# Counting clamped edges inside the edge loop instead of the attention loop

**Trace summary.** How to read it: one execution, slowest core, us unless ns; L and a number is a source line. 1 busy time by engine, 2 the same in 40 slices (tenths; PEclk the granted TensorE clock), 3 DMA queues, 4 the chain that set the end, 5 groups by cost and what they waited for, 6 DMA issues and landing times.

```text
span 5000.8 us, 50670 instructions
## 1 busy us (share of the span) xinstructions
PE 3228.8 (65%) x13966; PEld 1526.3 (31%) x13966; DVE 3053.0 (61%) x4159; ACT 1585.3 (32%) x3109; POOL 1345.2 (27%) x1152
## 2 busy tenths in 40 slices
PE   1857667575674833332783066766728999998479
PEld 0211121121111211111673044544504555554222
DVE  2857667575675846656999855555515665666432
ACT  0635445363453622222552034334302222220000
POOL 0000000000000002222773031121076888888400
PEclk9878788787887866666997566665669999999767
DMA  6140322404223210001784010010011111111122
GB/s 204 18 114 31 84 76 38 114 0 114 76 38 101 80 39 29 29 34 42 231 266 138 4 36 25 30 35 22 18 24 27 29 31 33 29 27 8 44 76 84
DMA packets 243831, 309.99 MB, mean 62 GB/s; under 512 B 52020, under 2 KB 183156, under 8 KB 242168
## 3 DMA queue, kind: packets, MB, share of 16 engines
q1 hardware_dynamic: 214008, 287.84, 19.5%
q0 software_dynamic: 29696, 20.97, 2.9%
HBM read 162.02 MB, written 146.67 MB: 62 GB/s over the span
## 4 chain that ended last, share of the span: by engine, by line
PE 44%; DVE 22%; issue 13%; POOL 8%; DMA 4%; SPq 4%; ACT 3%; another core or an unknown queue 2%; DVEq 0%; POOLq 0%; ACTq 0%
PE banks L1114 7%; POOL arena L780 7%; PE banks L837 5%; PE banks L848 5%; PE banks L857 4%; DMA parts_dram<-arena 2%; DVE work L1470 2%; PE banks L992 2%; DVE arena L1581 2%; PE banks L1170 2%; PE banks L1160 2%; PE banks L1105 1%; PE banks L1054 1%; PE banks L1099 1%
## 5 line engine op out<-in xcount | busy, mean ns | idle before, releaser
L1114 PE MATMUL banks<-arena 128*128 128x512 f32 (+1 forms) x1920 | 743.6, 529 | 110.8 <-issue 93.8
L1898 DVE TENSOR_TENSOR arena<-arena 128x1280 f32<-128x1280 f32 x320 | 471.7, 1491 | 346.7 <-PE banks L1114 261.7
L729 POOL COPY arena<-arena 128x16 int32 x8 | 1.6, 196 | 2184.5 <-DVE arena L1624 2184.5
L1114 PEld LDWEIGHTS banks<-arena 128*128 128x128 f32 x1920 | 370.1, 193 | 554.1 <-issue 531.7
L837 PE MATMUL banks<-arena 96*128 96x512 bf16 x1024 | 322.5, 426 | 315.6 <-DMA arena<-parts_dram 210.2
L1487 DVE TENSOR_TENSOR arena<-banks,arena 128x512 f32<-128x512 f32 x512 | 318.1, 684 | 262.0 <-DMA parts_dram<-arena 146.0
L780 POOL DMA_INDIRECT arena<-dst_dram,edges_now x336 | 412.5, 1228 | 102.4 <-issue 102.4
L1208 ACT ACTIVATE arena<-arena 128x512 f32<-128x512 f32 x512 | 299.5, 625 | 438.5 <-DVE arena L1487 438.5
L780 POOL DMA_INDIRECT arena<-src_dram,edges_now x336 | 407.6, 1213 | 99.5 <-issue 98.1
L1703 DVE TENSOR_TENSOR keys<-keys 128x1024 f32<-128x1024 f32 x264 | 376.2, 1486 | 2.3
L1487 DVE TENSOR_TENSOR keys<-banks,arena 128x512 f32<-128x512 f32 x512 | 317.7, 683 | 37.8 <-PE banks L837 35.2
(11 more groups left out here) (358 smaller groups left out, 5943.3 us busy)
## 6 DMA issues: line engine op xcount, KB each, us to landing
sorted_dram<-zeros SPq DMA_DIRECT2D x8, 8192.0 KB, 27.3
arena<-in_w SPq DMA_DIRECT2D x150, 384.0 KB, 4.4
arena<-parts_dram SPq DMA_DIRECT2D x192, 128.0 KB, 6.0
experts_dram<-keys SPq DMA_DIRECT2D x64, 256.0 KB
keys<-experts_dram SPq DMA_DIRECT2D x8, 2048.0 KB, 8.6
parts_dram<-arena SPq DMA_DIRECT2D x16, 768.0 KB, 7.4
slot_out_dram<-arena SPq DMA_DIRECT2D x40, 256.0 KB, 3.7
arena<-sorted_dram SPq DMA_DIRECT2D x150, 64.0 KB, 3.8
```

The source lines that it names most:

```text
L1114: last = pe.matmul(banks[:, bank, 0:part.shape[1]], ohl[:, s, t, :], part, start=False, stop=False, skip_group_check=True)
L1898: dve.tensor_tensor(rh[:, t % RH], oha[:, s, t:t + 1, :].broadcast_to([P, VALS, NB]), vals[:, s, t, :].unsqueeze(2).broadcast_to([P, VALS, ...
```

**Old kernel.**

| | us |
|---|---|
| time, median of 3 | 4974.67 |
| lowest to highest | 4973.29 to 5005.05 |
| time of the profiled execution | 5002.74 |
| its span in the profile | 5000.8 |
| TensorE busy in the span | 3228.8 |
| VectorE busy in the span | 3053.0 |
| ScalarE busy in the span | 1585.3 |
| GpSimd busy in the span | 1345.2 |
| mean granted TensorE clock | 0.773 |

**Reference program.**

```python
# L3_ffn, M = 8192 nodes; the indices are drawn from 0 .. 32767
h = (x_flat @ W_gat).reshape(M, HEADS, NUM_EXPERTS)
loops = jnp.arange(M, dtype=edge_index.dtype)
src = jnp.concatenate([edge_index[0], loops])
dst = jnp.concatenate([edge_index[1], loops])
a_src = (h * att_src).sum(-1)
a_dst = (h * att_dst).sum(-1)
e = jax.nn.leaky_relu(a_src[src] + a_dst[dst], negative_slope=0.2)
e_max = jax.ops.segment_max(e, dst, num_segments=M)
ee = jnp.exp(e - e_max[dst])
denom = jax.ops.segment_sum(ee, dst, num_segments=M)
alpha = ee / (denom[dst] + 1e-16)
msg = h[src] * alpha[:, :, None]
agg = jax.ops.segment_sum(msg, dst, num_segments=M).reshape(M, HEADS * NUM_EXPERTS) + b_gat
# ... layer norm, top 2 of 4, softmax -> w
for ei in range(NUM_EXPERTS):
    g = jnp.where(topk_i == ei, w, 0.0).sum(-1)
    hh = jax.nn.gelu(x @ W1[ei] + b1[ei], approximate=False)
    out = out + g[..., None] * (hh @ W2[ei] + b2[ei])
```

**Patch.** The nine chunks of an image leave the attention loop, with the groups, the two takings of the sums and the semaphore for them. The same 72 chunks are counted in the eight turns of the edge loop, nine a turn, behind columns 2, 5, 8, 11, 15, 18, 21, 24 and 28 of the 32; they are summed in the PSUM bank that the third loop used already, with the same 16-bit tables. The third loop is left as it was. The split of the keys for these chunks moves from ahead of the attention loop to just ahead of the edge loop, and its 16-bit result into two other buffers. Turns of plain columns without experts have a counter of their own (`vecD`).

```diff
--- before.py
+++ after.py
@@ -64,8 +64,8 @@
 CHUNK = 16
 AHEAD = 2
 TURNS = 16
-COUNT_GROUP, COUNT_GROUPS = 3, 3
-COUNT_CHUNKS = COUNT_GROUP * COUNT_GROUPS
+COUNT_GROUP, COUNT_CHUNKS = 3, 9
+COUNT_AT = [3 * j + 2 + j // 4 for j in range(COUNT_CHUNKS)]
 COUNTED = IMAGES * COUNT_CHUNKS
 REST = -(-(COLS // CHUNK - COUNTED) // TURNS)
 assert TURNS * TURNS * CHUNK == COLS and TURNS // AHEAD == IMAGES
@@ -80,7 +80,7 @@
 EXP_RANGE = 85.0
 ROUND = 12582912.0
 QMAX = 127.0
-VEC1, VEC2, VECB, VECC, VECF = 55, 30, 4, 22, 41
+VEC1, VEC2, VECB, VECC, VECF = 55, 30, 4, 22, 32
 
 
 def float_of_bits(bits):
@@ -354,7 +354,7 @@
         scattered = sem("scattered")
         cnt_spread = sem("cnt_spread")
         cnt_scattered = sem("cnt_scattered")
-        cnt_taken = sem("cnt_taken")
+        vecD = sem("vecD")
         acc_done = sem("acc_done")
         node_step = sem("node_step")
         vecB = sem("vecB")
@@ -465,7 +465,7 @@
         count_parts = L2["count_ring"].bitcast(BF16)\
             .rearrange("p (s n t) -> p s n t", s=COUNT_GROUP + 1, t=CHUNK)
         count_low, count_high = count_parts[:, :, 0:P, :], count_parts[:, :, P:P + NB, :]
-        key_parts = keys[1][:, 0:COUNTED * CHUNK].bitcast(BF16).rearrange("p (s n) -> p s n", s=2)
+        key_parts = [t[:, 0:COUNTED * CHUNK // 2].bitcast(BF16) for t in (x, xc)]
         key_ints = keys[1][:, COUNTED * CHUNK:3 * COUNTED * CHUNK].bitcast(I32).rearrange("p (s n) -> p s n", s=2)
         node_counts = sb("node_counts", [P, NB])
         x_pair, xn_pair = (x, xc), (xn, sq)
@@ -986,19 +986,7 @@
                 down(n, groups * SLOT_GROUP - (SLOT_GROUP - n))
 
 
-            def count_chunk(r, at, bank, start, stop):
-                pe.wait_ge(cnt_spread, at + 1)
-                for t in range(CHUNK):
-                    last = pe.matmul(banks[:, bank, 0:NB], count_low[:, r, :, t], count_high[:, r, :, t],
-                                     start=start and t == 0, stop=stop and t == CHUNK - 1, skip_group_check=True)
-                last.then_inc(cnt_scattered, 1)
-
             with pe.Fori(0, IMAGES) as b:
-                def count_group(n):
-                    for r in range(COUNT_GROUP):
-                        count_chunk(r, b * COUNT_CHUNKS + (n * COUNT_GROUP + r), 6 if n else 7,
-                                    r == 0 and n < 2, r == COUNT_GROUP - 1 and n != 1)
-
                 def layer_norm(k):
                     pe.wait_ge(ln_src, b * 2 + (IMAGES + k - 1))
                     for h in range(HALVES):
@@ -1016,12 +1004,9 @@
                     if k % 4 == 3:
                         last.then_inc(made_turned, 1)
                 layer_norm(2)
-                count_group(0)
                 pe.wait_ge(rolled, b * 2 + 2)
                 for s in range(2):
                     for h in range(HALVES):
-                        if s and h:
-                            pe.wait_ge(cnt_taken, b * 2 + 1)
                         pe.matmul(banks[:, 4 + 2 * s + h, :], wqkv[:, s * P:(s + 1) * P], L2["xr"][:, halves(h)],
                                   start=True, stop=True).then_inc(wqk_mm, 1)
                 for h in range(HALVES):
@@ -1063,9 +1048,7 @@
                     pe.wait_ge(pv_copied, b * 2 + (h + 1))
                     pe.matmul(banks[:, h, :], wout[:], xs[:, h, :], start=True, stop=True).then_inc(wout_mm, 1)
 
-                count_group(1)
                 layer_norm(3)
-                count_group(2)
                 pe.wait_ge(ln_done, norm_halves(b, 3) + 2)
                 for k in range(BLOCKS):
                     last = pe.matmul(banks[:, 4, k * GF:(k + 1) * GF], xn[:, k * P:(k + 1) * P], wgat[:],
@@ -1086,6 +1069,13 @@
                     last.then_inc(scattered, RH)
             pe.wait_ge(cnt_step, 3)
             plain, valid = (pe.value_load(counts_int[0:1, n:n + 1], min_val=0, max_val=COLS) for n in range(2))
+
+            def count_chunk(r, at):
+                pe.wait_ge(cnt_spread, at + 1)
+                for t in range(CHUNK):
+                    last = pe.matmul(banks[:, 3, 0:NB], count_low[:, r, :, t], count_high[:, r, :, t],
+                                     start=False, stop=False, skip_group_check=True)
+                last.then_inc(cnt_scattered, 1)
 
             def expert_part(n, b, s):
 
@@ -1121,6 +1111,9 @@
                     for n in range(AHEAD * CHUNK):
                         edge_column(n, pair * 2 + s)
                         expert_part(n, pair * 2 + s, s)
+                        if n in COUNT_AT:
+                            j = COUNT_AT.index(n)
+                            count_chunk(j % COUNT_GROUP, (pair * 2 + s) * COUNT_CHUNKS + j)
             with pe.Fori(0, TURNS - 1) as outer:
                 with pe.If((outer + 1) * (TURNS * CHUNK) < plain):
                     with pe.Fori(0, TURNS // AHEAD) as inner:
@@ -1133,7 +1126,7 @@
                     with pe.Fori(0, TURNS) as inner:
                         c = outer * TURNS + inner
                         with pe.If((COUNTED + c) * CHUNK < valid):
-                            count_chunk(COUNT_GROUP - 1, COUNTED + c, 3, False, False)
+                            count_chunk(COUNT_GROUP - 1, COUNTED + c)
             for n in range(4):
                 last = pe.matmul(banks[:, n, :], zeros16[:, 0:P], zeros16[:], start=False, stop=True,
                                  skip_group_check=True)
@@ -1546,13 +1539,11 @@
                 .then_inc(bias_made, 1)
             dve.wait_ge(bias_made, 1)
 
-            def layer_norm(b, k, x=x, beside=None):
+            def layer_norm(b, k, x=x):
                 for h in range(HALVES):
                     dve.wait_ge(ln_mean, norm_halves(b, k) + (h + 1))
                     dve.tensor_tensor(xc[:, halves(h)], x[:, halves(h)], banks[:, h, :], ALU.subtract)\
                         .then_inc(ln_centered, 1)
-                if beside:
-                    beside()
                 dve.wait_ge(ln_centered, norm_halves(b, k) + 2)
                 for h in range(HALVES):
                     dve.wait_ge(ln_rstd, norm_halves(b, k) + (h + 1))
@@ -1734,15 +1725,12 @@
                         go(last)
                 return last
 
-            counted = slice(0, COUNTED * CHUNK)
-            go(split_keys(key_ints, counted, go))
-            go(dve.tensor_copy(key_parts, key_ints))
             tables = (count_low[:, COUNT_GROUP], count_high[:, COUNT_GROUP])
             go(dve.tensor_copy(tables[0], iota128.unsqueeze(2).broadcast_to([P, P, CHUNK])))
             go(dve.tensor_scalar(tables[1], iota64.unsqueeze(2).broadcast_to([P, NB, CHUNK]), float(NB), None, ALU.add))
             go(dve.memset(node_counts[:], 0.0))
 
-            def spread_chunk(r, at, low, high):
+            def spread_chunk(r, at, low, high, go):
 
                 dve.wait_ge(cnt_scattered, at + 1)
                 for n, (out, key) in enumerate(((count_low[:, r], low), (count_high[:, r], high))):
@@ -1754,17 +1742,6 @@
 
             with dve.Fori(0, IMAGES) as b:
                 go = Chain(dve, vecF, b, VECF)
-
-                def spread_group(n):
-                    for r in range(COUNT_GROUP):
-                        j = n * COUNT_GROUP + r
-                        low, high = (key_parts[:, s, bass.ds(b * (COUNT_CHUNKS * CHUNK) + j * CHUNK, CHUNK)] for s in range(2))
-                        spread_chunk(r, b * COUNT_CHUNKS + j, low, high)
-
-                def take_counts(bank, n):
-                    dve.wait_ge(cnt_scattered, b * COUNT_CHUNKS + ((n + 1) * COUNT_GROUP + COUNT_GROUP))
-                    dve.tensor_tensor(node_counts[:], node_counts[:], banks[:, bank, 0:NB], ALU.add).then_inc(cnt_taken, 1)
-                    dve.wait_ge(cnt_taken, b * 2 + (2 if n else 1))
 
                 dve.wait_ge(x2_in, b * 16 + (16 * IMAGES + 16))
                 dve.wait_ge(made_in, b * (16 * PAIRS) + 16 * PAIRS)
@@ -1782,8 +1759,7 @@
                 dve.wait_ge(ln_src, b * 2 + (IMAGES + 1))
 
 
-                layer_norm(b, 2, beside=lambda: spread_group(0))
-                take_counts(7, 0)
+                layer_norm(b, 2)
                 for h in range(HALVES):
                     dve.wait_ge(wv_mm, b * 2 + (h + 1))
                     dve.tensor_tensor(v2[:, 4 * h:4 * h + 4, :], banks[:, h, :].rearrange("p (k n) -> p k n", k=4),
@@ -1811,7 +1787,6 @@
                     if k + 1 < BLOCKS:
                         softmax_in(k + 1)
                     softmax_out(k)
-                spread_group(1)
                 for h, (dst, src) in enumerate(((slice(SHIFT, SHIFT + HALF), slice(0, HALF)),
                                                 (slice(SHIFT + HALF, L), slice(0, HALF - SHIFT)),
                                                 (slice(0, SHIFT), slice(HALF - SHIFT, HALF)))):
@@ -1824,8 +1799,7 @@
                 dve.wait_ge(ln_src, b * 2 + (IMAGES + 2))
 
 
-                layer_norm(b, 3, beside=lambda: spread_group(2))
-                take_counts(6, 2)
+                layer_norm(b, 3)
```

(26 more changed lines are left out.)

**Predicted.** TensorE was taken to set the pace in the edge loop, busy all 100 us of a stretch. 4974.7 + 141 - 40 = 5076 us; the forecast was 5074 us, range 5025 to 5108, slower by over 1% at 86%.

**Effect.** The edit cost 1.4% of the run time.

| | us |
|---|---|
| before, median | 4978.26 |
| after, median | 5047.88 (5037.93 to 5072.02) |
| ratio after to before | 1.0136, 95% interval 1.0106 to 1.0167 |
| span of the profiled execution | 5064.0 (before 5000.8) |
| mean granted TensorE clock | 0.783 (before 0.773) |

The medians are of ten executions of each kernel. The change costs 70 us, 1.4%. The forecast was 5074 us with a range of 5025 to 5108.

A forecast was written before the change was run, and what follows sets the result against it.

The forecast's parts named there:

- The term of 141 us: Edge loop: 1152 count products added to TensorE at 0.122 us each, 141 us, about 18 us a turn.
- fully exposed in the edge loop: Edge loop: TensorE is busy all 100 us of a stretch, so all 141 us of added products lengthen the path.
- The term of -40 us: Attention loop: removing the count groups saves 7 us an image, less about 2 for the clock: 5 x 8 = 40 us.
- 7 us an image: Attention loop: 4.6 us before the last normalisation, perhaps 0.4 from VectorE, 1.5 at the gate products, under 1 from the first group.
- the fear for the clock: Attention loop: with TensorE idle more, projections may get the lower clock for longer, costing about 2 us an image.
- The strongest way to no loss: At steady 2.4 GHz products take 65 ns, adding 75 us; attention loop returns 58 us: 4992 us; within 1% given 10%.
- Moving the split of the keys: Ahead of the edge loop: the split moves under the wait for the first gathers and costs nothing.

The follow-up runs named there:

- products at 61 ns: Kernel after, with only the 64 moving columns of a count product read side by side, weights still 32 bytes apart (wrong counts): 4991.83 us, ratio to before 1.0008.
- products at 117 ns: Kernel after, with only the 128 weight columns of a count product read side by side, moving columns still 32 bytes apart (wrong counts): 4995.16 us, ratio to before 0.9991.

**Why the prediction was right, and where it missed.**

**Main cause.** The kernel became 70 us slower (5047.88 against 4978.26) because 1152 count products of 123 ns each moved from the attention loop, where TensorE waits for other engines, into the turns of the edge loop with expert products (the expert turns), where it is busy all the time. Taking the counting out of the edge loop, all else equal, brought 4920 us and shortened the expert turns from 981.5 to 839.8 us: 141.7 us, and 1152 x 0.123 is 141.7. With a quarter of the products they were 29 us longer than with none, with all of VectorE's comparisons in place.

**The term of 141 us.** The prediction took 122 ns a product, from a stretch of the attention loop where the granted clock was 0.85, and put 141 us on TensorE's path in the expert turns. It measured 141.9 us there. The step that a product does not halve at 2.4 GHz was right, and the kernel before shows it within one group of 48 products, in the middle of which the clock falls. They take 5.95 us from 3044.53 to 3050.48, 124 ns each, and in a stretch of 2.40 us at either level 22 of them are at work.

```profile
3044.60:3047.00 2.40, 2.40 (x22) 2.40 (x20) 1.21 (x3) 0.00 (x0) 0.00 (x0) 1.00 0.00 0
3048.00:3050.40 2.40, 2.40 (x22) 2.40 (x21) 0.00 (x0) 0.00 (x0) 0.00 (x0) 0.50 0.00 0
```

(The columns are the stretch, us, busy us and instructions of TensorE, its weight load, VectorE, ScalarE and GpSimd, the granted clock, DMA share, GB/s.) The prediction's own figure came from a looser place: the 49 of its window are products at work in it, one of them a gate product, and not products started in it. The 48 count products up to that gate product take 6.03 us (3056.91 to 3062.94), 126 ns each with a wait of 0.2 us in it.

The runs show what the price rests on: the operands lie 32 bytes apart. With both read side by side (and so with wrong counts) a product takes 29 ns at the same granted clock of 1.00, 16 of them 0.47 us instead of 1.96; that kernel takes 4944.9 us, faster than before (ratio 0.9932, 0.9898 to 0.9966), though part of that may be the shorter halts at the start of its expert turns that its trace shows. The price is that of reading, which fits that the clock does not touch it. This fits the Trainium skill, SBUF — State Buffer, Door 1: The DMA port swizzle, which says that SBUF is read in lines of 16 bytes and that each step to a new line costs extra; here every element is a new line. No run here tried other steps than 32 bytes and 2.

**The step that failed: "fully exposed in the edge loop".** It is exposed in the expert turns, but 22 us come back in the two plain turns behind them, from 194.0 to 172.0 us, a term that the sum did not have. The kernel before was at a second limit already, the gathers: GpSimd starts two for each column, with indices that VectorE makes ready for 16 columns at a time. GpSimd was busy 80 us in 100, which I read as slack; with 0.30 us between gathers it never stopped. Its waits in the edge loop of the kernel before, with those of VectorE for gathers:

```profile
DVE arena L1879 <- DMA arena<-dst_dram,edges_now: 48.8, 4, 17.3
...
POOL pool_spare L715 <- DVE edges_now L1863: 29.8, 1, 29.8
```

After:

```profile
POOL pool_spare L715 <- DVE edges_now L1837: 126.9, 16, 36.7
...
DVE arena L1853 <- DMA arena<-dst_dram,edges_now: 28.2, 2, 17.1
```

Before, GpSimd waited once for indices (29.8 us, at the end of the first halts) and never again, while VectorE waited for gathers four times in the plain turns, 48.8 us. After, GpSimd waited 16 times, 126.9 us, 36.7 of it at those halts, and VectorE only twice, 28.2 us. The timelines near the end of the expert turns show the same: before, a batch of gathers (L715 is its start) begins 23.4 us after its indices were ready (L1862),

```profile
4461.91 0.18 DVE L1862 TENSOR_SCALAR edges_now<-keys 128x16 int32 x1 [0.16 <-DVE arena L1889]
...
4485.35 0.97 POOL L715 TENSOR_TENSOR pool_spare<-pool_spare 128x1 f32<-128x1 f32 x1
```

after, 0.5 us (L1836).

```profile
4485.69 0.17 DVE L1836 TENSOR_SCALAR edges_now<-keys 128x16 int32 x1 [0.16 <-DVE arena L1863]
...
4486.24 0.19 POOL L715 TENSOR_TENSOR pool_spare<-pool_spare 128x1 f32<-128x1 f32 x1 [5.95 <-DVE edges_now L1837]
```

So before the change the gathers lagged by 23 us near the end of the expert turns, and the plain turns paid for it. The lag grew step by step: from 3788 us on, fourteen batches took 696.6 us, 49.8 each, where TensorE, at 3.01 us a column, let VectorE make the next indices ready every 48.1. After the change the batches start 57.0 us apart, which is TensorE's time for 16 columns and four or five chunks, and the gathers keep up.

The next table has the edge loop of every kernel (us). Its last column is TensorE's idle time at the start of the expert turns, in the first or second of which TensorE, VectorE and ScalarE halt for 20 us and more at a time. The cause of these halts is open, also why they add up to 53 to 61 us in six kernels and to 7 or 9 in two.

| | expert turns | plain turns | stage | idle at the start |
|---|---|---|---|---|
| products at 29 ns | 821.2 | 207.3 | 1028.5 | 7 |
| no counting, additions on GpSimd | 819.1 | 214.7 | 1033.8 | 9 |
| before | 839.6 | 194.0 | 1033.6 | 61 |
| no counting | 839.8 | 188.2 | 1028.0 | 56 |
| a quarter of the products | 868.4 | 173.4 | 1041.8 | 53 |
| products at 61 ns | 919.9 | 173.0 | 1092.9 | 57 |
| products at 117 ns | 974.4 | 170.2 | 1144.6 | 53 |
| after, products at 123 ns | 981.5 | 172.0 | 1153.5 | 55 |

With expert turns of 868 us or more, what follows them takes 170 to 173 us, and each further microsecond is paid in full. With shorter ones the plain turns take longer, and the whole stage stays at 1028 to 1034 us: there the gathers set the end. The row of 29 ns is no proof that TensorE's 34 us of products are free: the kernel with a quarter of the products has the same 34 us and the same comparisons, but 53 us of idle time at the start, and takes 1041.8 us, 14 more than without counting.

**What paces the gathers.** In the kernel before, a gather that meets a spread on VectorE takes 1.45 us instead of 0.94 and ends 0.81 us behind it (4199.14 + 1.49 = 4200.63; 4199.99 + 1.45 = 4201.44):

```profile
4199.14 1.49 DVE L1898 TENSOR_TENSOR arena<-arena 128x1280 f32<-128x1280 f32 x1 [1.51 <-PE banks L1114]
...
4199.99 1.45 POOL L780 DMA_INDIRECT arena<-src_dram,edges_now  x1 [0.30 <-issue]
...
4201.75 0.94 POOL L780 DMA_INDIRECT arena<-dst_dram,edges_now  x1 [0.30 <-issue]
...
4202.15 1.49 DVE L1898 TENSOR_TENSOR arena<-arena 128x1280 f32<-128x1280 f32 x1 [1.52 <-PE banks L1114]
```

Two gathers then fill one column of 3.01 us, which is TensorE's period: here the three engines march in step. While VectorE prepares the next 16 columns, a gather beside its longer operations takes up to 2.5 us, and there, it seems, the batch loses its 1.5 us. GpSimd does not show as the slow one by its busy time of 80 us in 100. The Trainium skill, SBUF — State Buffer, Who interferes with whom, says that a VectorE instruction with two inputs in SBUF contends with a GpSimd instruction that reads SBUF. The trace agrees as far as that a gather here, which reads its indices from SBUF, ends only after the spread. When 1.3 us of additions were put on GpSimd ahead of each batch, in a kernel that counts nothing, a batch took 50.6 us instead of 49.6: GpSimd's time does set the pace. The edge loop grew by 6 us and not by 27, as GpSimd did not wait the 31 us at the start that it had waited without the additions. That the spreads lengthen the gathers is argued from the timeline; no run took the spreads away from the gathers.

**The term of -40 us.** The prediction took 7 us an image off and put 2 back because projections might meet a lower clock. It measured 6.3 us an image, 50 in all. The loss is there but small: the query and key projections took 6.19 us at a mean granted clock of 0.59, where they had taken 5.46 at 0.66 before, and the 16 products behind them 1.95 us both times. From the first of these products to the first of those 16 it is 0.7 us more, not 2. Before (L1005 mean, L1025 and L1030 projections):

```profile
3050.48 3.69 PE L1005 MATMUL banks<-work,mean_all 128*128 128x512 f32 x4
...
3088.38 5.46 PE L1025 MATMUL banks<-arena,wqkv 128*128 128x512 f32 x8
...
3093.68 1.95 PE L1030 MATMUL banks<-wqkv,arena 128*128 128x128 f32 x16
```

After (L1010 and L1015 are the same projections):

```profile
3078.48 6.19 PE L1010 MATMUL banks<-arena,wqkv 128*128 128x512 f32 x8 [5.97 <-issue]
...
3084.51 1.95 PE L1015 MATMUL banks<-wqkv,arena 128*128 128x128 f32 x16
```

And the clock gave more back elsewhere: the four products of the mean at the end of an image took 3.69 us before, at a granted clock of 0.50, and 1.98 after, at 1.00. Over the attention loop the mean granted clock was 0.62 before and 0.63 after. So the fear for the clock was the part of that term that was sized wrong, and the term came out at 50 us instead of 40.

**The sum.** 4974.7 + 141 - 40 = 5076 was the sum, and 5074 the forecast, without a reason for the 2; 142 - 50 - 22 = 70 was measured. Two terms missed in the same direction, 10 and 22 us, and the range down to 5025 held them: the number is right by its main term, and the miss of the second limit was covered by the width of the range. The strongest way to no loss that it named, products of 65 ns at 2.4 GHz, did not come: they took 123. (Its 58 us for the whole of the attention loop's gain is 56 by the 7 us an image that it lists.) Moving the split of the keys cost nothing, as forecast: from the first VectorE product of the last image to the first spread it is 138.4 us after and 146.6 before.

**What to carry to other kernels.**

Work that fills gaps of an engine is not free on that engine elsewhere: price the instructions where they go, by a stretch where that engine is busy all the time. Before adding work there, look for a second limit by the waits, not by busy shares: GpSimd at 80% never waited for its input, and the end of the edge loop was then set by it. And where a product's price hardly moves with the granted clock, look at how its operands are laid out: here it was worth more (103 us between the medians of the kernels with 123 and 29 ns a product) than the place of the work. What a table laid out so that both are read side by side with right counts would cost VectorE, no run here shows.

**What was not expected of the hardware.**

A bf16 product of 128 weights and 64 columns took 29 ns with both operands side by side, 61 with only the weights at 32 byte steps, 117 with only the columns, and 123 with both, all at granted clock 1.00. The moving columns are the dearer ones: 64 of them cost more than 128 weights. With both at 32 byte steps the price was the same at a granted clock of 0.50 as at 1.00.

The last stage, behind the last plain product, which no kernel here changed, took 262 to 300 us in the profiled executions (before 289, after 282, weights side by side 262, both side by side 300), with a mean granted clock of 0.74 in the shortest and 0.64 in the longest. TensorE's busy time for the same 365 instructions was 190 us in the one and 228 in the other, and that is the whole difference. So the same work can lie 38 us apart with the clock that it meets, and the idle time at the start of the expert turns some 50 us, with no change that was meant for either. A median of few runs is not enough to judge a term of 20 us, and a stage read from one trace has to be looked at for such idle time first. A trace also shows only its own execution: the one with the weights side by side has the shortest last stage and yet took 40 us more than the median of its kernel.
